# Wv loaded ahead of Wq, the dca keys centred by VectorE, the first Y in two parts, and a new order

**Trace summary.** The page is one execution under the profiler, slowest core; times in us unless marked ns, Lnnn a source line. Parts: engine busy times, 40 slices in busy tenths (PEclk is TensorE's granted clock), DMA queues, the critical chain, the costliest instruction groups (busy, mean ns, idle before and its releaser), DMA issues.

```text
span 187.1 us, 3899 instructions; the slowest of 8 cores (180.0 to 187.1 us)
## 1 busy us (share of the span) xinstructions
PE 171.7 (92%) x1356; PEld 119.4 (64%) x1356; DVE 163.6 (87%) x357; ACT 154.9 (83%) x342; POOL 75.7 (40%) x54
## 2 busy tenths in 40 slices
PE   7697778799995999999999999999999999999990
PEld 7556546456671667776667675777566867666650
DVE  1789899999999769998999899987899999999942
ACT  3255338999994769999999999999999999878880
POOL 7012337799697140974747199003201002011110
PEclk9999999999998599999999999999999999999998
DMA  6899998400303117500000024540000000000033
GB/s 151 228 321 252 338 267 304 173 9 8 80 3 107 55 24 277 159 17 0 2 0 4 4 87 168 213 154 7 0 2 0 4 4 0 0 0 0 0 93 88
DMA packets 8404, 16.84 MB, mean 90 GB/s; under 512 B 2774, under 2 KB 3798, under 8 KB 8384
## 3 DMA queue, kind: packets, MB, share of 16 engines
q1 hardware_dynamic: 8380, 16.58, 29.1%
q10 hardware_dynamic: 4, 0.00, 0.0%
HBM read 15.63 MB, written 0.82 MB: 88 GB/s over the span
## 4 chain that ended last, share of the span: by engine, by line
PE 58%; DVE 14%; ACT 9%; issue 7%; POOL 5%; DMA 3%; ACTq 1%; SPq 0%
PE Z L511 12%; PE Z L690 10%; PE Z L642 7%; PE Z L635 7%; PE Z L580 4%; PE Z L714 4%; PE Z L653 4%; ACT Pb L1249 4%; DMA Yf<-yT 3%; ACT W L1128 3%; POOL kr L407 2%; POOL dr L407 2%; PE Z L704 2%; DVE kvar L1713 2%; PE Z L606 2%
## 5 line engine op out<-in xcount | busy, mean ns | idle before, releaser
L1249 ACT ACTIVATE Pb<-Z,nmax 100x345 f32<-100x345 f32 x64 | 34.8, 558 | 2.9 <-DVE nmax L1731 2.6
L407 POOL TENSOR_TENSOR kr<-kvar,half 128x16 f32<-128x16 f32 (+1 forms) x9 | 29.1, 3236 | 17.3 <-DVE kvar L1715 17.0
L1731 DVE TENSOR_REDUCE nmax<-Z 100x2 f32<-100x690 f32 x32 | 27.6, 864 | 0.0
L642 PEld LDWEIGHTS Z<-ident,Pb 100*128 100x128 f32 (+1 forms) x192 | 19.0, 147 | 7.9 <-issue 3.8
L642 PE MATMUL Z<-ident,Pb 100*128 100x100 f32 (+1 forms) x192 | 23.2, 254 | 0.2
L1263 ACT ACTIVATE PTs<-Z 128x400 f32<-128x400 f32 (+1 forms) x48 | 23.0, 515 | 0.1
L690 PE MATMUL Z<-W,XQT 128*100 128x512 fp8e4 (+1 forms) x96 | 21.7, 361 | 0.1
L635 PE MATMUL Z<-KT,QT 32*100 32x361 f32 x128 | 19.3, 511 | 2.2 <-DVE XNTlow L1673 2.1
L1128 ACT ACTIVATE W<-RAW,wscale 128x1408 int8<-128x1408 f32 x12 | 17.9, 1504 | 0.0
L1120 ACT ACTIVATE W<-RAW 128x1408 fp8e4<-128x1408 f32 x12 | 16.6, 1385 | 0.0
L690 PEld LDWEIGHTS Z<-W,XQT 128*100 128x100 bf16 x96 | 11.2, 124 | 6.2 <-issue 1.5
(11 more groups left out here) (201 smaller groups left out, 458.3 us busy)
## 6 DMA issues: line engine op xcount, KB each, us to landing
RAW<-w1r SPq DMA_DIRECT2D x4, 704.0 KB, 16.0
RAW<-w2r SPq DMA_DIRECT2D x4, 704.0 KB, 4.6
RAW<-w3r SPq DMA_DIRECT2D x4, 704.0 KB, 4.2
Yf<-yT SPq DMA_DIRECT2D x4, 361.0 KB, 7.6
wqf<-wq SPq DMA_DIRECT2D x2, 512.0 KB, 8.5
wof<-wo SPq DMA_DIRECT2D x1, 1024.0 KB, 11.5
XC<-x SPq DMA_DIRECT2D x4, 200.0 KB
out<-OUT SPq DMA_DIRECT2D x4, 200.0 KB
```

The costliest lines, as they stand in the source:

```text
L407: pool.tensor_tensor(dst, src, half[0:rows, 0:n], ALU.pow).then_inc(ready, 1)
L642: mm = pe.transpose(S[k][0:ROWS[c], j * S1:j * S1 + S1], Pb[0:S1, g % 2, j, c * P:c * P + ROWS[c]], ident[0:S1, 0:S1])
L1249: act.activation(Pb[0:S1, g % 2, j, :], S[k][0:S1, 0:MAIN], ACT.Exp, bias=nmax[b % 2][:, h:h + 1], accum_out=rsum[b % 2][:, h:h + 1]).then ...
L1731: dve.tensor_reduce(nmax[b % 2][:, h:h + 2], Z[0:S1, k:k + 2, 0:MAIN], X, ALU.max, negate=True).then_inc(s_max, 1)
```

**Old kernel.**

| | us |
|---|---|
| median of 3 runs | 189.23 (188.97 to 189.34) |
| the profiled execution | 188.91, span 187.1 on core 0 |
| spans of the 8 cores in it | 180.0 to 187.1 |
| TensorE matmul busy | 171.7 (92%) |
| VectorE busy | 163.6 (87%) |
| ScalarE busy | 154.9 (83%) |
| GpSimd busy | 75.7 (40%) |

**Task.**

```python
k_dca, v_dca = split(y[:, -16:] @ Wkv_dca + bkv_dca)
k_dca = ln_per_head(k_dca, kn_dca_w, kn_dca_b)     # 16 heads of 32
q = ln_per_head(layernorm(x) @ Wq + bq, qn_w, qn_b)
k = ln_per_head(y[:, :-16] @ Wk + bk, kn_w, kn_b)
v = y[:, :-16] @ Wv + bv
ctx = attn(q, k, v) + attn(q, k_dca, v_dca)
x = x + ctx @ Wo + bo
x = x + ffn(layernorm(x))                          # three ternary products, 8 bit activations
```

**Change tried.** Wv's load goes out ahead of both loads of Wq. The first Y is loaded, copied and subtracted in two parts, columns 0 to 127 and 128 to 360. The dca keys are projected with keys on partitions, biased by VectorE from a row that is loaded as 64 copies, and centred by VectorE; the four products with the centring matrix go. The difference for Wv moves from GpSimd to VectorE, that of the second half of Wq from VectorE to GpSimd. The lists of TensorE, ScalarE, VectorE and GpSimd are in a new order through the whole kernel, of which the beginnings stand here.

```diff
 SyncE
             load_wk(1)
-            load_y(0)
+            load_first_y(0)
+            load_first_y(1)
             load_x(0)
+            load_w(wvf, wv, wv_loaded)
             load_wq(0)
             load_wq(1)
             load_w(Yd, ydT, yd_loaded)
             load_w(Wkd, wkd, wkd_loaded)
-            load_w(wvf, wv, wv_loaded)
+            load_bkd()
...
 TensorE
             def project_dca_k(k):
                 pe.wait_ge(yd_loaded, 16)
                 pe.wait_ge(wkd_loaded, 16)
-                for c in range(QC):
-                    for i in range(KC):
-                        mm = pe.matmul(S[k][:, c * DK_ROWS:(c + 1) * DK_ROWS], Wkd[:, i, c * P:(c + 1) * P], Yd[:, i, :],
-                                       start=i == 0, stop=i == KC - 1)
-                mm.then_inc(dk_step, 1)
-
-            def centre_dca_k(k):
-                pe.wait_ge(dk_step, DK_BIASED)
-                for c in range(QC):
-                    mm = pe.matmul(S[k][0:DK_ROWS, c * P:(c + 1) * P], DKT[:, c, :], centre[:, :], start=True, stop=True)
+                for c in range(KC):
+                    mm = pe.matmul(S[k][0:DK_ROWS, :], Yd[:, c, :], Wkd[:, c, :], start=c == 0, stop=c == KC - 1)
                 mm.then_inc(dk_step, 1)
...
-            project_k(0, 0, 3)
-            project_k(0, 1, 0)
-            turn_x(0, 7)
-            project_k(0, 2, 2)
-            pe.wait_ge(bk_ready, 1)
-            project_dca_k(4)
-            project_q(0, 1)
-            pe.wait_ge(k_biased, 1)
-            centre_dca_k(3)
-            pe.wait_ge(xt_low, 1)
-            project_v(0, 0, 7)
...
+            project_k(0, 0, 4)
+            project_k(0, 1, 2)
+            pe.wait_ge(bk_ready, 1)
+            project_k(0, 2, 7)
+            pe.wait_ge(k_biased, 1)
+            turn_x(0, 4)
+            pe.wait_ge(k_biased, 2)
+            project_v(0, 0, 2)
+            project_dca_k(6)
+            project_v(0, 1, 0)
+            project_q(0, 1)
+            pe.wait_ge(b_copied, 1)
+            turn_k(0, 0, 5)
+            pe.wait_ge(xt_low, 1)
+            project_v(0, 2, 4)
...
 VectorE
+            def centre_dca():
+                dve.wait_ge(dk_step, DK_BIASED)
+                then(dve.tensor_reduce(md[:, :], heads(DK[:, :]), X, ALU.add))
+                dve.scalar_tensor_tensor(out=heads(DK[:, :]), in0=spread(md[:, :], HD), scalar=-1.0 / HD, in1=heads(DK[:, :]),
+                                         op0=ALU.mult, op1=ALU.add).then_inc(dk_step, 1)
...
-            high_y(0)
-            low_w(Wk, wkf, slice(1, 2), wk_high, 2, k_ready)
-            low_y(0)
+            high_first_y(0)
+            high_first_y(1)
+            low_first_y(0)
+            low_first_y(1)
             stats_x(0)
             moments_x(0)
+            low_w(Wk, wkf, slice(1, 2), wk_high, 2, k_ready)
+            bias_k(0, 0, 4)
             norm_x(0)
+            low_w(Wv, wvf, slice(0, KC), wv_high, 1, v_ready)
+            bias_k(0, 1, 2)
+            var_k(0, 0)
             low_w(Wq, wqf, slice(0, 2), wq_high, 1, q_ready)
...
             refine_k()
+            centre_dca()
+            norm_k(0, 0)
+            norm_k(0, 1)
...
 GpSimd
             x_norm(0)
-            low_w(Wv, wvf, slice(0, KC), wv_high, 1, v_ready)
+            low_w(Wq, wqf, slice(2, 4), wq_high, 2, q_ready2)
             low_y(1)
```

More of the change, by code:

```diff
@@ L211, in build @@
         y_high, y_low, y_loaded = sem("y_high"), sem("y_low"), sem("y_loaded")
+        y0_high, y0_low = sem("y0_high"), sem("y0_low")
+        y0_loaded = [sem(f"y0_loaded{i}") for i in range(2)]
         x_bn, x_mv, x_var, x_rstd, x_normed, xt_done, xt_high, xt_low, xb_ready = (
@@ L525, in spread_bias @@
                 for c in range(QC):
-                    mm = pe.matmul(S[k][:, c * P:(c + 1) * P], bT[:, c, 0:1].to_broadcast([P, P]), centre[:, :], start=True, stop=True)
+                    mm = pe.matmul(S[k][:, c * P:(c + 1) * P], bT[:, c:c + 1].to_broadcast([P, P]), centre[:, :], start=True, stop=True)
                 mm.then_inc(bk_spread, 1)
@@ L597, in project_k @@
                 if c == 0 and b > 0:
-                    pe.wait_ge(y_high, b + 1)
-                    pe.wait_ge(y_low, b + 1)
+                    pe.wait_ge(y_high, b)
+                    pe.wait_ge(y_low, b)
+                if c == 1 and b == 0:
+                    pe.wait_ge(y0_high, 2)
+                    pe.wait_ge(y0_low, 2)
                 project_y(b, c, k, Wk, k_done)
@@ new lines, in _ @@
+            project_k(1, 1, 5)
+            pe.wait_ge(q_biased, 1)
+            turn_k(0, 2, 1)
+            pe.wait_ge(kt_full, 2)
+            project_dca_v(2)
+            pe.wait_ge(v_copied, 3)
+            project_v(1, 0, 4)
+            pe.wait_ge(kt_full, 3)
+            turn_dca(1)
+            pe.wait_ge(dk_step, 2)
+            turn_q(0, 6)
+            pe.wait_ge(dv_copied, 1)
+            turn_x(1, 2)
+            project_k(1, 2, 3)
+            pe.wait_ge(qt_full, 1)
+            pe.wait_ge(k_biased, 3)
@@ new lines, in _ @@
+            scores(0, 2, 1, 0)
+            pe.wait_ge(k_biased, 7)
+            pe.wait_ge(kt_full, 5)
+            scores(0, 3, 0, 5)
+            pe.wait_ge(xt_low, 3)
+            project_v(1, 2, 7)
+            pe.wait_ge(pt_copied, 5)
+            weigh(0, 2)
+            project_q(2, 3)
+            pe.wait_ge(v_copied, 6)
+            turn_p(0, 2, 0, 7)
+            pe.wait_ge(pt_copied, 6)
+            pe.wait_ge(p_exp, 14)
+            scores(0, 3, 1, 4)
+            turn_q(1, 6)
+            context(0, 0, 0)
@@ new lines, in _ @@
+            project_k(2, 1, 1)
+            context(0, 1, 0)
+            pe.wait_ge(w_sum, 1)
+            turn_p(0, 2, 1, 2)
+            pe.wait_ge(p_exp, 16)
+            project_k(2, 2, 4)
+            turn_p(0, 2, 2, 5)
+            pe.wait_ge(qt_full, 2)
+            turn_p(0, 3, 0, 6)
+            pe.wait_ge(q_biased, 3)
+            turn_x(3, 3)
+            pe.wait_ge(pt_copied, 7)
+            turn_k(1, 2, 7)
+            pe.wait_ge(pt_copied, 9)
+            turn_p(0, 3, 1, 5)
+            turn_d(0, 2)
@@ new lines, in _ @@
+            pe.wait_ge(pt_copied, 10)
+            turn_k(2, 0, 6)
+            pe.wait_ge(k_biased, 8)
+            project_k(3, 0, 1)
+            pe.wait_ge(d_copied, 1)
+            pe.wait_ge(xt_low, 4)
+            scores(1, 0, 0, 2)
+            pe.wait_ge(kt_full, 7)
+            scores(1, 0, 1, 6)
+            pe.wait_ge(k_biased, 9)
+            turn_p(0, 3, 2, 4)
+            context(0, 2, 0)
+            pe.wait_ge(pt_copied, 11)
+            fold_bias(5)
+            context(0, 3, 0)
@@ new lines, in _ @@
+            pe.wait_ge(p_exp, 18)
+            scores(1, 1, 0, 2)
+            pe.wait_ge(pt_copied, 12)
+            pe.wait_ge(bo_ready, 1)
+            scores(1, 1, 1, 4)
+            pe.wait_ge(k_biased, 10)
+            project_q(3, 1)
+            pe.wait_ge(p_exp, 22)
+            turn_p(1, 0, 0, 2)
+            turn_p(1, 0, 1, 6)
+            turn_r(0, 7)
+            context_d(0, 0)
+            pe.wait_ge(pt_copied, 13)
+            scores(1, 2, 0, 2)
+            pe.wait_ge(pt_copied, 14)
@@ new lines, in _ @@
+            turn_q(2, 6)
+            pe.wait_ge(rt_copied, 1)
+            turn_p(1, 0, 2, 7)
+            pe.wait_ge(p_exp, 24)
+            scores(1, 2, 1, 4)
+            pe.wait_ge(qt_full, 3)
+            project_v(2, 0, 6)
+            pe.wait_ge(pt_copied, 15)
+            turn_p(1, 1, 0, 7)
+            pe.wait_ge(p_exp, 26)
+            turn_k(2, 1, 3)
+            pe.wait_ge(ctx_normed, 1)
+            turn_p(1, 1, 1, 0)
+            pe.wait_ge(p_exp, 28)
+            turn_p(1, 1, 2, 4)
@@ L974, in _ @@
-            gate(0, 0, 1)
-            context(2, 3, 7)
+            scores(2, 1, 0, 1)
+            scores(2, 1, 1, 3)
+            pe.wait_ge(kt_full, 10)
+            turn_p(2, 0, 0, 0)
+            pe.wait_ge(pt_copied, 24)
+            project_v(2, 2, 6)
+            pe.wait_ge(pt_copied, 25)
+            turn_p(2, 0, 1, 0)
+            pe.wait_ge(v_copied, 8)
+            turn_p(2, 0, 2, 7)
+            pe.wait_ge(p_exp, 38)
+            turn_r(1, 2)
+            pe.wait_ge(pt_copied, 26)
@@ new lines, in _ @@
+            scores(2, 2, 0, 0)
+            context(1, 3, 5)
+            pe.wait_ge(rt_copied, 2)
+            turn_d(1, 2)
+            pe.wait_ge(p_exp, 40)
+            scores(2, 2, 1, 3)
+            pe.wait_ge(v_copied, 9)
+            pe.wait_ge(pt_copied, 27)
+            scores(2, 3, 0, 6)
+            pe.wait_ge(d_copied, 2)
+            turn_p(2, 1, 0, 2)
+            context_d(1, 5)
+            pe.wait_ge(p_exp, 42)
+            turn_k(3, 1, 1)
+            turn_q(3, 0)
+            pe.wait_ge(pt_copied, 28)
@@ new lines, in _ @@
+            turn_p(2, 1, 1, 2)
+            pe.wait_ge(ctx_normed, 2)
+            turn_p(2, 1, 2, 5)
+            pe.wait_ge(p_exp, 44)
+            scores(2, 3, 1, 3)
+            pe.wait_ge(kt_full, 11)
+            project_v(3, 0, 1)
```

(306 more changed lines are left out.)

1007 lines of the change are left out of this document (346 added, 661 removed).

**After the run.** Slower: a run takes 1.0% more time than it did.

The changed kernel takes 190.3 us (median of 20 runs, 189.55 to 192.42), the kernel before 189.18 us in the same comparison. The ratio is 1.010, with a 95% interval of 1.007 to 1.013: slower by 1.0%, some 1.9 us. Ratios and means go by the fast executions alone (three of the 20 of the kernel before took over 201 us), so a ratio here is not the quotient of two medians.

A forecast was written before the change was run, and what follows sets the result against it. The prediction took TensorE to bound the kernel, busy 171.7 of 187.1 us. Gains of 1.06 + 0.4 + 0.7 + 1.0, less 0.4 us given back, made about 2.8 us: 186.4 us predicted, between 183.2 and 190.2, chance of slower 0.28.

The forecast's parts named there:

- TensorE bounds the kernel: Whole kernel: TensorE busy 171.7 of 187.1 us; left to win are idle time in the first 60 us and low clock.
- The new centring: Dca keys: centring products go, 1.06 us of TensorE gained; VectorE gets two passes over 64x512, by the queries' about 0.7 us each.
- the second term: VectorE's added passes for centring the dca keys: 0.4 us given back, subtracted from the gains.
- The start: First Y in two parts: high copy up to 0.8 us earlier, first key product stalls in the middle; 0.4 us gained.
- The wait for the first normed keys: TensorE's 1.68 us wait while key norms are prepared: shrinks or moves as early Wv fills TensorE; 0.7 us gained.
- The wait for the low part of x at 57 us: 2.15 us wait at 57.5 us, low clock behind: 4.5 us could go, 1 us counted for the slowest core.
- The way to a slower time that the prediction named: VectorE's 1.4 us of new passes delay first normed keys, TensorE idles over 2 us, low clock follows: about 191.5 us.

**Why the prediction was wrong.**

The main cause of the slower time: VectorE's two new passes that centre the dca keys stand right ahead of the pass that norms the first block of keys, for which TensorE waits 1.94 to 2.59 us, and behind that wait TensorE's clock falls to 1.2 GHz on six cores of eight. With nothing but the centring (and ScalarE's square of its result) put behind the norms of the first two blocks, the changed kernel went from 1.010 to 1.0033 times the time before; with nothing but idle products in that wait, which bring no result earlier, to 1.0035. Each takes away two thirds of the loss. What the second takes away is the price of the clock and not of the wait, which stays. The mean granted clock, 0.988 before and 0.979 in the changed kernel, was 0.983 and 0.986 in these two. The new dca keys alone, put into the kernel before, cost 0.64% (0.15 to 1.13%) of the 1.0%.

- That TensorE bounds the kernel, and that what can be won or lost is its idle time and its clock in the first 60 us, was right: the larger part of the loss is there. Before 66 us the eight cores of the profiled execution have 16 stretches of 3.41 us at the low clock, and five before the change, one of them twice as long.
- The new centring: the prediction counted 1.06 us of products as gained and 0.4 us of VectorE's added passes as given back. The products do go, but the second term failed. The passes take 0.68 + 1.37 us on the slowest core, with nothing of TensorE's to hide them; put alone into the kernel before, they lengthened its wait on the slowest core by 1.3 us (from 1.68 to 2.98 us), and five cores of eight fell to the low clock behind it. Net, the new keys alone cost 0.64%, some 1.2 us, so by this estimate the price is about 2.3 us (1.2 + 1.06) where 0.4 us stood; by the interval of that run it is 1.3 to 3.2 us.
- The start: the prediction took the copy of the first Y, and with it the first key product, to begin up to 0.8 us earlier and then to stall on Wk's second half, for a gain of 0.4 us. Both came: the product begins at 8.8 instead of 9.5 us in the mean of the cores, and then waits 0.3 to 3.0 us, with three cores at the low clock from 11 us on. The 0.4 us was not there to win by that alone: when Wk's second half was made first, beside the move of the centring and that of GpSimd's subtraction told below, TensorE waited 1.4 to 2.1 us for the dca keys' weights, which now land behind Wv.
- The wait for the first normed keys was to shrink or move for a gain of 0.7 us. The keys came about 2 us earlier (26.6 instead of 28.5 us in the mean of the cores), but TensorE came for them earlier still: the wait was 1.9 to 2.6 us long, and six cores of eight fell to the low clock behind it, where before none did. This was the step with the wrong sign.
- The wait for the low part of x at 57 us was to go, for 1 us on the slowest core. It went, and the order put two others in its place: 2.1 us at 40 us and 1.5 us at 54 us, both behind passes of VectorE that GpSimd held up, and seven low stretches behind them where the old wait had five. With GpSimd's subtraction for the output weights put behind two inverse roots, and the centring of the second queries ahead of the copy of the third Y, both waits went, and one of 2.8 us for the third Y came instead (ratio 1.0073), so nothing was won.
- The way to a slower time that the prediction named, new passes that delay the first normed keys, over 2 us of idle time and a lower clock in several places, is what happened, but for the keys being late only against TensorE and not against the kernel before; it was priced at 191.5 us and given 0.28, and the forecast was made from the other terms.

What is left, some 0.35%, was not isolated. From 66 us on TensorE is idle for 1.3 to 1.7 us in the changed kernel, summed over its gaps above 0.15 us, and for 0.2 to 0.4 us before, through waits for ScalarE's copies and rounding in the new order. That is of the right size, but no run took it away alone. Against it stands that with the centring, GpSimd's subtraction, the centring of the second queries and Wk's second half all moved, the time was that of the kernel before (1.001, 0.998 to 1.004), though TensorE then idled 2.0 to 2.2 us behind 66 us. The split of the first Y and the early Wv were not run alone either. GpSimd's subtractions at 16 and 24 us also hold VectorE ahead of the first normed keys, 2.2 and 0.7 us on the slowest core; no run moved them, but in the kernel before they cost that list as much (2.2 and 1.4 us on its slowest core), so they can hardly make the difference between the two kernels.

VectorE's hold by GpSimd is what the traces show: in the changed kernel a variance step took 2.33 us instead of 0.17 us, ending 0.04 us after GpSimd's subtraction, and with that subtraction put later in GpSimd's list it took 0.17 us. The Trainium skill's page "SBUF — State Buffer" ("SBUF: two separate sides") says that the two engines share one pair of ports of SBUF, the memory on the chip, under an exclusive lock, and that the instruction that starts first has it whole, where VectorE has two inputs in SBUF (against a GpSimd pass that reads SBUF) or runs in a 2-port mode. By that rule held passes end only after GpSimd's, and the four that were held on the slowest core did, 0.04 to 1.07 us behind it.

**What to carry to other kernels.**

Before work is moved from TensorE to another engine, look at what that engine stands ahead of: a pass in front of the result that TensorE waits for next can cost its whole length there (1.3 of 1.36 us here, in the old order), and here putting it two calls later took back two thirds of the loss. Price a wait of TensorE like those here (1.5 to 3 us) with the clock that may follow, from rows of the same matmul at either level, and not by its length alone. When an order is planned from the durations of single passes, look for passes of GpSimd that subtract large tensors beside VectorE passes on the path; moving one without checking what it meets next only moved the wait here.

**What had not been expected of the hardware.**

- GpSimd does not hold VectorE with every pass. In the changed kernel GpSimd's inverse root of a key block ran from 35.96 to 38.88 us (the row below), and within it VectorE's norming of the dca keys, with both inputs in SBUF, and the scaling of x took the time that they take elsewhere; the second fence is VectorE's timeline:

```profile
35.96 2.92 POOL L427 TENSOR_TENSOR kr<-kvar,half 128x16 f32<-128x16 f32 x1 [1.30 <-DVE kvar L1740]
```

```profile
36.70 0.68 DVE L1634 TENSOR_TENSOR DK<-DK,dr 64x512 f32<-64x512 f32 x1
...
37.91 0.53 DVE L1678 TENSOR_SCALAR XN<-XC,xmv,xr 100x512 f32<-100x512 f32 x1
```

  Here the measurement is narrower than the rule of the Trainium skill's page "SBUF — State Buffer", and the measurement decides: the large subtractions held VectorE, the inverse roots did not. A pass with one of its two inputs in PSUM, where TensorE writes its products, was not held by a subtraction: with GpSimd's pass moved, the low part of x took its usual 0.56 us at 53.40 us while GpSimd subtracted (52.88 to 55.27 us).
- The same wait is not followed by the low clock every time. In the changed kernel TensorE waited 2.09 us at 41 us on its slowest core, and the products behind it went to 0.63 us each; with the wait for the first normed keys filled with idle products, core 5 waited 2.10 us at the same place and went on at 0.39 to 0.40 us, and four of the eight cores, once at the full clock, left it no more before 183 us. In the kernel before, cores 3 and 5 waited 2.47 and 2.84 us for the low part of the second Y, right ahead of the first normed keys, and stayed at the full clock (core 5 below); in the changed kernel two cores did so behind waits of 1.94 and 2.21 us. So the length of one wait does not settle it, and the cause above holds for most cores and not for each.

```profile
27.63 0.47 PE L511 MATMUL Z<-Wkhigh,Y1high 128*128 128x512 f32 x1 [2.84 <-POOL Y1low L404]
...
31.87 0.39 PE L511 MATMUL Z<-Wkhigh,Y1low 128*128 128x512 f32 x1
```
